# A selective-scan layer: three fp32r products for the chunk state, and a new order of the output addition and of ScalarE's first taps

## The chip, the cores and the metric

The kernel runs on one core of one Trainium2 chip. The metric is the device time of one execution in microseconds (us). TensorE is called PE in the rows, VectorE DVE, ScalarE ACT, GpSimd POOL and SyncE SP.

## What is computed

The input x has 2 sequences of 2048 tokens with 256 values each. It is normalised, goes through a state-space layer and, beside it, through a mixture of 32 experts, and both are added to x. The change touches the state-space layer alone:

```python
zxbcdt = hidden_states @ W_in                     # z, xBC, dt
xBC = silu(sum(xp[:, k:k + Ls, :] * conv_w[k] for k in range(4)) + conv_b)
x, Bt, Ct = split(xBC)                            # 64 heads of 64, state size 128
xdt = x * dt
Y_diag = einsum('bcln,bcsn,bhcls,bcshp->bclhp', Cc, Bc, Lmat, xdt)       # inside a chunk
states = einsum('bcln,bhcl,bclhp->bchpn', Bc, decay_states, xdt)        # what a chunk adds to the state
Y_off = einsum('bcln,bchpn,bhcl->bclhp', Cc, states_in, state_decay)    # from the state before
y = Y_diag + Y_off + x * D
yf = y * silu(z);  y = yf * rsqrt(mean(yf * yf) + eps) * norm_weight
out = x_in + y @ W_out + experts
```

## The kernel before, in words

Stages a to d (up to about 300 us) normalise the input, compute B, C, their products and dt, and run the experts. They are not touched. Stage e (`stage_e`, `scan`, from line 964) does the rest, and nearly all of the time is spent there.

Stage e walks through 8 turns of 32 steps. A step is one chunk of 128 tokens for one group of 8 heads (512 channels); 16 steps go through the 2048 tokens of a sequence, and a turn holds two groups. So 16 steps are one cycle: chunks 0 to 15 with one set of weights. During a cycle the weights of the next group are loaded and split into a high fp32r part (ScalarE, chunks 2 and 3 for z, 6 and 7 for the output, 10 and 11 for x) and a low part (GpSimd in chunks 2, 3, 10, 11 for z and x, VectorE in chunks 7 and 8 for the output). Products that are split so are done as three fp32r products (`PASSES`: high by high, high by low, low by high).

All five engines run the same loop, `step(G, n, sq)`, each with its own list written out by hand, and wait for each other by counting semaphores (`need`). An engine takes its list in order, so a wait holds up all that is behind it on that engine. The lists in one step n:

- PE (line 1803): transposes the x of step n+1 into tokens (`turn_x`, L1746), the product of C with the state (`from_state`, L1756), 16 small products inside the chunk (`in_chunk`, L1765), in even steps a decay product (L1736), the product of B with the decayed x, which is the state that the chunk adds (`state`, L1774, fp32), the first z pass (L1715), the transposition of y of the step before (`turn_y`, L1781), the other two z passes, in even steps a decay product, the x projection of step n+5 (L1699), the output product with the high part of y (`out_high`, L1795), a decay product, and the output product with the low part (`out_low`, L1800).
- VectorE (line 1623): the convolution taps 1 to 3 for step n+4, two tiles each (`tap_k`, L1530), the weighing of exp(decay) by CB^T (`weigh`, L1551; three per even step, one per odd step), xdt of step n+1 (L1537), y from the state and from the chunk (L1562, L1568), the new state (L1579), the low part of y transposed (L1586), and the addition of the output product to the sum in SBUF (`add_out`, L1597).
- ScalarE (line 1442), even step: the first tap of tile 0 (L1396), the exponential of a decay product (L1412), the first tap of tile 1, the copy of the x tokens (L1418), squares (L1440), another exponential, the high part of y (L1424), a third exponential. Odd step: one exponential, both first taps, silu of z, x copy, silu of x, squares, silu of x, high part of y, silu of z (L1408). Exponential and silu need different function tables, so each step has one table load.
- GpSimd (line 1320): the scaled old state Sd (L1323), the decayed x of step n+1 (L1314), x times D (L1318), y plus that (L1328), y times silu(z) (L1331), and in four chunks a low part of weights (L1301, L1307).
- SP issues the loads in the same rhythm.

Three buffers matter. The PSUM tile `psSO` is shared by the state product and the output products: the state product of step n waits for the addition of step n-1, and the high output product of step n waits for the new state of step n:

```python
            def out_high(G, n, inside=True):

                if inside:
                    need(pe, s_ok, n_st(G, n))
```

`psSeg` holds one decay product, so the next waits until the last is weighed (`m_ok`). The staging ring in SBUF has four slots; it carries x in units of 256 tokens at the start and at the change of sequence, and at the change of sequence also the finished sums of the first sequence and the residual, two slots for one pair of chunks.

Of the kernel before, what the change touches and what calls it, by code (L numbers as in the profile page):

```python
# [22 lines left out]
F32R = mybir.dt.float32r  # L23
# [940 lines left out]
def stage_e(nc, v):  # L964
# [10 lines left out]
    with ExitStack() as cx:  # L975
# [21 lines left out]
        xdt, xdec = two("xdt", [P, GH, HD]), two("xdec", [P, GH, HD])  # L997
# [80 lines left out]
def scan(nc, sem, v):  # L1078

    (ident, ssq, xn, CT, Btok, CBT, acc, wx, wz, wo, wst, gr, segR, segL, cacc, xs, zs, dec, xt, xdt, xdec, S, Sd, y, yT, junk, flat,  # L1080
     psX, psZ, psT, psSO, psSeg, psYo, psYd, STEPS, TURNS, SEGS, HH, TU, CREDIT, ring, ve, rt, r0) = (v[n] for n in (
         "ident ssq xn CT Btok CBT acc wx wz wo wst gr segR segL cacc xs zs dec xt xdt xdec S Sd y yT junk flat "
# [9 lines left out]
    tap0, x_ok, z_ok, exp_ok, xt_ok, yth_ok, sq_ok, wh_ok = act_sems = [s(n) for n in (  # L1092
        "tap0", "x_ok", "z_ok", "exp_ok", "xt_ok", "yth_ok", "sq_ok", "wh_ok")]
    tap, conv, xdt_ok, m_ok, u_ok, v_ok, s_ok, acc_ok, ytl_ok, wol_ok = dve_sems = [s(n) for n in (
        "tap", "conv", "xdt_ok", "m_ok", "u_ok", "v_ok", "s_ok", "acc_ok", "ytl_ok", "wol_ok")]
    xdec_ok, sd_ok, xD_ok, v2_ok, yf_ok, wl_ok = pool_sems = [s(n) for n in ("xdec_ok", "sd_ok", "xD_ok", "v2_ok", "yf_ok", "wl_ok")]
# [4 lines left out]
    u_in = [s(f"u_in{i}") for i in range(4)]  # L1101
# [27 lines left out]
    ring_x = lambda m: ring[m % 4][:, :].rearrange("p (k t) -> p k t", k=KT)  # L1129
    kept = lambda j: ring[2 * (j % 2)][:, :].rearrange("p (c d) -> p c d", d=HID)  # L1130
    ring_r = lambda j: ring[2 * (j % 2) + 1][:, :].rearrange("p (c d) -> p c d", d=HID)
    halves = [wst[:, 0:512], wst[:, 512:], flat(xdec[0]), flat(xdec[1]), flat(xdt[0]), flat(xdt[1])]
# [33 lines left out]
    with nc.Block() as block:  # L1166
        @block.sync
        def _(sp):
# [19 lines left out]
            def load_unit(b, m):  # L1188

                if b or m >= 4:  # L1190
                    sp.wait_ge(xl_ok, UNITS * b + m - 3)
                sp.dma_start(ring_x(m), v["xn_dram"][b][:, :, m * SEG:(m + 1) * SEG]).then_inc(u_in[m % 4], 16)

            def load_pair(j):
# [5 lines left out]
                need(sp, m_ok, 2 * at(G, n) + 2)  # L1200
                c = slice(2 * j, 2 * j + 2)
                sp.dma_start(CT[:, j * SEG:(j + 1) * SEG], v["ct_dram"][1][:, j * SEG:(j + 1) * SEG]).then_inc(pair_in[j], 16)
                sp.dma_start(Btok[:, c, :], v["btok_dram"][1][:, c, :]).then_inc(pair_in[j], 16)
                sp.dma_start(CBT[:, c, :], v["cbt_dram"][1][:, c, :]).then_inc(pair_in[j], 16)
# [27 lines left out]
            def turn(G, sq):  # L1232
                for m in range(SEGS):
# [5 lines left out]
                    load_seg(gi, a, min(sq + past, B - 1))  # L1239

# [12 lines left out]
                    if G == TURN_B - 1:  # L1253
                        if gl == 1:
                            load_unit(1, k)
                        if gl == 1 and k >= 2:
                            load_pair(k - 2)
                            keep_acc(k - 2)
                    if G == TURN_B:
# [3 lines left out]
                        if 2 <= m < 4:  # L1263
                            load_res(m - 2)
                        if 5 <= m < 5 + UNITS:
                            store_out(m - 5)
                        if 6 <= m < 12:
# [9 lines left out]
            load_unit(0, 2)  # L1277
            load_unit(0, 3)
            for i in range(2):
                sp.dma_start(halves[2 * KT + i].rearrange("p (t n) -> p t n", n=HID),  # L1280
                             W_out[i * 2 * P:(i + 1) * 2 * P, :].rearrange("(t p) n -> p t n", p=P)).then_inc(w0_in[2 * KT + i], 16)
            load_seg(0, 0, 0)
            load_seg(0, 1, 0)
            sp.dma_start(CBT[:, :, :], v["cbt_dram"][0]).then_inc(rest_in, 16)
# [585 lines left out]
```

## Time and profile before

| | us |
|---|---|
| time, median of 3 runs | 2597.42 (2596.14 to 2597.87) |
| the profiled execution's own time | 2597.59 |
| its span, first to last instruction | 2595.9 |
| PE busy | 2364.4 (91%) |
| VectorE busy | 2126.1 (82%) |
| ScalarE busy | 1743.6 (67%) |
| GpSimd busy | 1625.8 (63%) |

Busy times are those of the whole span. A matmul's end is modelled, and matmuls overlap, so the time that a group of matmuls takes is read from its start to the start of the next group. A row of a timeline gives the start in us from the span's start, the time from the start of the first to the end of the last instruction that it merges, the engine, the line, the operation, the tiles written and read, the shapes and the count, and in square brackets the idle time ahead of it with who ended it. Neighbouring instructions of one engine overlap at their ends by about 0.1 us, so the time that one takes in the queue is read from start to start as well.

### The profile page before, as it was taken

What the parts mean: (1) busy time and instruction counts of PE and PEld (TensorE: products, weight loads), DVE (VectorE), ACT (ScalarE), POOL (GpSimd) and SP (SyncE); (2) the same over time, 40 slices, a digit from 0 to 9 for tenths busy, and PEclk for the clock granted to TensorE, in tenths of its full rate; (3) what the DMA queues carried; (4) which work ended last, traced back from release to release, by engine and by line L of the source; (5) the groups of instructions that cost most, each with busy time, mean ns of one, the idle gap of its engine ahead of it and who ended that gap; (6) DMA issues with size and microseconds to landing.
All of it is one profiled execution on the core that took longest, in us unless ns stands there. A gap on an engine that the chain in (4) does not pass through costs nothing. (4 is left out here: it accounts for less than half of the span.)

```text
span 2595.9 us, 57513 instructions
## 1 busy us (share of the span) xinstructions
PE 2364.4 (91%) x20924; PEld 1873.1 (72%) x20924; DVE 2126.1 (82%) x4187; ACT 1743.6 (67%) x3177; POOL 1625.8 (63%) x1442
## 2 busy tenths in 40 slices
PE   3627489999999999999999999999999999999996
PEld 3625367777777777777777777777777777777775
DVE  7785379888888888888889888988888888888886
ACT  1414367777777777777777767677777777777775
POOL 3127456666767676766666666666666666666664
PEclk9959789999999999999999999999999999999998
DMA  5828660000000000000012111100000000000002
GB/s 176 315 68 219 157 132 15 16 19 16 20 16 11 12 24 12 24 11 24 12 47 68 51 39 53 54 12 22 12 24 11 24 12 24 12 23 13 16 19 67
DMA packets 97729, 123.60 MB, mean 48 GB/s; under 512 B 13392, under 2 KB 73834, under 8 KB 97002
## 3 DMA queue, kind: packets, MB, share of 16 engines
q1 hardware_dynamic: 81414, 97.78, 11.8%
q0 software_dynamic: 10256, 13.11, 3.1%
q10 hardware_dynamic: 5780, 9.02, 1.2%
q8 instruction: 171, 2.80, 0.5%
q14 instruction: 108, 0.88, 0.1%
HBM read 83.56 MB, written 44.71 MB: 49 GB/s over the span
## 5 line engine op out<-in xcount | busy, mean ns | idle before, releaser
L1314 POOL TENSOR_TENSOR xdec<-xdt,gr 128x512 f32<-128x512 f32 x257 | 268.2, 1044 | 734.9 <-DVE xdt L1537 662.9
L1530 DVE SCALAR_TENSOR_TENSOR conv<-psX,gr,conv 128x256 f32<-128x256 f32 x1548 | 659.5, 476 | 32.9 <-ACT conv L1396 32.5
L1412 ACT ACTIVATE psSeg<-psSeg 128x512 f32<-128x512 f32 x516 | 300.3, 582 | 410.8 <-PE psSeg L1736 408.7
L1765 PEld LDWEIGHTS psYd<-xdt,dec 128*64 128x64 f32 x8192 | 260.2, 138 | 184.8 <-issue 184.8
L1551 DVE TENSOR_TENSOR dec<-psSeg,CBT_e 128x512 f32<-128x512 f32 x516 | 351.9, 682 | 10.3 <-ACT psSeg L1412 9.2
L1331 POOL TENSOR_TENSOR y<-y,zs 128x512 f32<-128x512 f32 x256 | 332.7, 1299 | 20.1
L1328 POOL TENSOR_TENSOR y<-y,xt 128x512 f32<-128x512 f32 x256 | 330.5, 1291 | 0.0
L1597 DVE TENSOR_TENSOR acc<-acc,psSO 128x256 f32<-128x256 f32 x241 | 101.1, 420 | 250.5 <-PE psSO L1800 250.3
L1765 PE MATMUL psYd<-xdt,dec 128*64 128x64 f32 x8192 | 295.5, 225 | 0.0
L1396 ACT ACTIVATE conv<-psX,gr 128x256 f32<-128x256 f32 x516 | 276.6, 564 | 2.3 <-PE psX L1699 1.6
L1318 POOL TENSOR_TENSOR xt<-xt,gr 128x512 f32<-128x512 f32 x257 | 268.3, 1044 | 0.0
L1715 PE MATMUL psZ<-wz_hi,xn_hi 128*128 128x512 f32 x516 | 243.3, 552 | 17.2 <-ACT zs L1408 17.2
L1774 PE MATMUL psSO<-xdec,Btok_e 128*128 128x512 f32 x480 | 257.1, 617 | 0.6 <-DVE acc L1597 0.6
L1424 ACT CAST yT_hi<-psT 128x512 fp32r<-128x512 f32 x257 | 150.2, 585 | 150.8 <-PE psT L1781 150.8
L1756 PE MATMUL psYo<-S,CT_e 128*128 128x512 f32 x480 | 245.7, 594 | 0.0
L1699 PE MATMUL psX<-xn_hi,wx_hi 128*128 128x260 f32 x1036 | 220.9, 295 | 25.8 <-DVE xn_lo L1542 24.9
L1323 POOL TENSOR_TENSOR Sd<-S,gr 128x512 f32<-128x512 f32 x224 | 241.2, 1077 | 0.0
L1736 PE MATMUL psSeg<-segR,segL 91*128 91x256 bf16 x1034 | 204.4, 279 | 23.1 <-DVE dec L1551 21.3
L1699 PE MATMUL psX<-xn_lo,wx_hi 128*128 128x260 f32 x1036 | 209.1, 283 | 0.0
L1699 PE MATMUL psX<-xn_hi,wx_lo 128*128 128x260 f32 x1036 | 208.7, 283 | 0.0
L1699 PEld LDWEIGHTS psX<-xn_hi,wx_hi 128*128 128x128 f32 x1036 | 168.5, 190 | 38.9 <-issue 26.5
L1715 PEld LDWEIGHTS psZ<-wz_hi,xn_hi 128*128 128x128 f32 x516 | 95.9, 189 | 135.5 <-ACT zs L1408 65.9
(264 smaller groups left out, 5481.3 us busy)
## 6 DMA issues: line engine op xcount, KB each, us to landing
wexp<-in_w_expert SPq DMA_DIRECT2D x32, 384.0 KB, 4.3
wst<-in_L_attn_W_in ACTq DMA_DIRECT2D x16, 512.0 KB, 3.7
wst<-in_L_attn_W_out SPq DMA_DIRECT2D x16, 512.0 KB, 3.5
wst<-in_L_attn_W_in SPq DMA_DIRECT2D x16, 512.0 KB, 3.7
gr<-grp_dram SPq DMA_DIRECT2D x17, 272.0 KB, 2.8
grp_dram<-grp SPq DMA_DIRECT2D x1, 4352.0 KB, 17.3
odd_dram<-zrow SPq DMA_DIRECT2D x1, 4224.0 KB, 26.7
segL<-acs_dram SPq DMA_DIRECT2D x260, 12.0 KB
```

Source lines behind the costliest of these rows:

```text
L1314: nc.gpsimd.tensor_tensor(xdec[n % 2][:, :, :], xdt[n % 2][:, :, :], per_head(n, 2), ALU.mult).then_inc(xdec_ok, 1)
L1318: nc.gpsimd.tensor_tensor(xt[n % 2][:, :, :], xt[n % 2][:, :, :], bc_h(d), ALU.mult).then_inc(xD_ok, 1)
L1328: nc.gpsimd.tensor_tensor(y[n % 2][:, :, :], y[n % 2][:, :, :], xt[n % 2][:, :, :], ALU.add).then_inc(v2_ok, 1)
L1331: nc.gpsimd.tensor_tensor(flat(y[n % 2]), flat(y[n % 2]), zs[(n // SG) % 2][:, n % SG, :], ALU.mult).then_inc(yf_ok, 1)
L1396: nc.scalar.activation(cacc[q % 2][:, j, :], x_bank(G, q, j)[:, 0:SEG], ACT.Identity, scale=const(q, j, 0), bias=const(q, j, KC)).then_inc ...
L1412: nc.scalar.activation(psSeg[:, :, :], psSeg[:, :, :], ACT.Exp).then_inc(exp_ok, 1)
L1530: nc.vector.scalar_tensor_tensor(cacc[q % 2][:, j, :], x_bank(G, q, j)[:, k:k + SEG], const(q, j, k), cacc[q % 2][:, j, :], ALU.mult, ALU. ...
L1551: nc.vector.tensor_tensor(d, psSeg[:, :, :], CBT[:, chunk(n), :].unsqueeze(1).to_broadcast([P, HH, P]), ALU.mult).then_inc(m_ok, 1)
L1699: mm = nc.tensor.matmul(x_bank(G, q, j)[:, 0:SEG + KC], wx[w][:, k, c0:c0 + P], xn[x][:, k, t0:t0 + SEG + KC], start=(i == 0 and k == 0), ...
L1715: mm = nc.tensor.matmul(psZ[:, :], xn[x][:, k, t0:t0 + P], wz[gpar(n)][w][:, k, :], start=(i == 0 and k == 0), stop=(i == 2 and k == KT - 1))
L1765: mm = nc.tensor.matmul(psYd[t0:t0 + P // 2, h, :], dec[(n // SG) % 2][:, n % SG, h, t0:t0 + P // 2], xdt[n % 2][:, h, :], start=True, sto ...
L1774: nc.tensor.matmul(psSO[:, :], Btok[:, chunk(n), :], flat(xdec[n % 2]), start=True, stop=True).then_inc(st_mm, 1)
```

## The change

The state product becomes three fp32r products. For that B is kept in SBUF as a high and a low part, and the decayed x is computed once in fp32 (`xdf`, GpSimd), cast to its high part by ScalarE (`high_dec`) and reduced to its low part by GpSimd (`low_dec`, between the two operations on y). To make room, CB^T is held for 8 chunks in place of 16 and loaded piece by piece, the staging ring has two slots in place of four, and B arrives through two small buffers (`bst`), from which ScalarE and VectorE make its parts (`b_high`, `b_low`) in the first steps of each sequence. VectorE's `add_out` of step n moves to step n+1, behind both tiles of tap 1. ScalarE's two first taps of odd steps move ahead of the exponential. The start-up list on SP is reordered, and the first weights are staged in `xt` in place of `xdec`.

```diff
-        Btok, CBT = sb("Btok_e", [P, NC, NS]), sb("CBT_e", [P, NC, P])
+        Btok, CBT = sb("Btok_e", [P, 2, NC, NS], F32R), sb("CBT_e", [P, NC // 2, P])
...
-        ring = [sb(f"ring{i}", [P, 2 * HID]) for i in range(4)]
+        ring = [sb(f"ring{i}", [P, 2 * HID]) for i in range(2)]
...
-        xdt, xdec = two("xdt", [P, GH, HD]), two("xdec", [P, GH, HD])
+        xdt = two("xdt", [P, GH, HD])
+        xd, xdf = hi_lo("xd", [P, GH, HD]), sb("xdf", [P, GH, HD])
+        bst = two("bst", [P, 2, NS])
...
             def load_unit(b, m):
 
-                if b or m >= 4:
-                    sp.wait_ge(xl_ok, UNITS * b + m - 3)
-                sp.dma_start(ring_x(m), v["xn_dram"][b][:, :, m * SEG:(m + 1) * SEG]).then_inc(u_in[m % 4], 16)
+                if b or m >= 2:
+                    sp.wait_ge(xl_ok, UNITS * b + m - 1)
+                sp.dma_start(ring_x(m), v["xn_dram"][b][:, :, m * SEG:(m + 1) * SEG]).then_inc(u_in[m % 2], 16)
...
+            def load_b(b, j):
+
+                if b or j >= 2:
+                    sp.wait_ge(bl_ok, UNITS * b + j - 1)
+                sp.dma_start(bst[j % 2][:, :, :], v["btok_dram"][b][:, 2 * j:2 * j + 2, :]).then_inc(b_in[j % 2], 16)
+
+            def load_cbt(M):
+
+                if M >= 4:
+                    need(sp, m_ok, 4 * (M - 3))
+                j = M % UNITS
+                sp.dma_start(CBT[:, 2 * (M % 4):2 * (M % 4) + 2, :], v["cbt_dram"][M // (SEGS * TURN_B)][:, 2 * j:2 * j + 2, :]).then_inc(cbt_in[M % 4], 16)
...
-                if j >= 2:
-                    sp.wait_ge(o_out[j % 2], 16 * (j // 2))
-                sp.dma_start(kept(j), pair_rows(v["acc_dram"], j)).then_inc(u_in[2 * (j % 2)], 16)
-                sp.dma_start(ring_r(j), pair_rows(res_dram, j)).then_inc(u_in[2 * (j % 2) + 1], 16)
+                if j >= 1:
+                    sp.wait_ge(o_out[(j - 1) % 2], 16 * ((j - 1) // 2 + 1))
+                sp.dma_start(kept(j), pair_rows(v["acc_dram"], j)).then_inc(u_in[0], 16)
+                sp.dma_start(ring_r(j), pair_rows(res_dram, j)).then_inc(u_in[1], 16)
...
                 need(pool, xdt_ok, at(G, n) + 1)
-                need(pool, st_mm, n_st(G, n - 2))
-                nc.gpsimd.tensor_tensor(xdec[n % 2][:, :, :], xdt[n % 2][:, :, :], per_head(n, 2), ALU.mult).then_inc(xdec_ok, 1)
+                need(pool, xdl_ok, at(G, n))
+                nc.gpsimd.tensor_tensor(xdf[:, :, :], xdt[n % 2][:, :, :], per_head(n, 2), ALU.mult).then_inc(xdec_ok, 1)
+
+            def low_dec(G, n):
+
+                need(pool, xdh_ok, at(G, n) + 1)
+                nc.gpsimd.tensor_tensor(xd[lo][:, :, :], xdf[:, :, :], xd[hi][:, :, :], ALU.subtract).then_inc(xdl_ok, 1)
...
                 nc.gpsimd.tensor_tensor(y[n % 2][:, :, :], y[n % 2][:, :, :], xt[n % 2][:, :, :], ALU.add).then_inc(v2_ok, 1)
+                low_dec(G, n + 1)
                 need(pool, v2_ok, at(G, n) + 1)
...
+            low_dec(0, 0)
 
             pool.dma_start(v["res_dram"][0:TOK, :], v["odd_dram"][0:TOK, :], accum_op=ALU.add,
...
+            def high_dec(G, n):
+
+                need(act, xdec_ok, at(G, n) + 1)
+                need(act, st_mm, n_st(G, n - 1))
+                nc.scalar.copy(xd[hi][:, :, :], xdf[:, :, :]).then_inc(xdh_ok, 1)
+
+            def b_high(b, j):
+
+                act.wait_ge(b_in[j % 2], 16 * (UNITS // 2 * b + j // 2 + 1))
+                if b:
+                    need(act, st_mm, n_st(TURN_B - 1, NC + 2 * j + 1))
+                nc.scalar.copy(Btok[:, 0, 2 * j:2 * j + 2, :], bst[j % 2][:, :, :]).then_inc(bh_ok, 1)
...
                     decay(G, n + 3, 0)
+                    high_dec(G, n + 1)
...
                 else:
-                    decay(G, n + 2, 1)
                     first_tap(G, n + 4, 0)
                     first_tap(G, n + 4, 1)
+                    decay(G, n + 2, 1)
                     silu_z(G, n + 1)
...
                     silu_z(G, n + 2)
+                    high_dec(G, n + 1)
...
+            def b_low(b, j):
+
+                dve.wait_ge(bh_ok, UNITS * b + j + 1)
+                nc.vector.tensor_tensor(Btok[:, 1, 2 * j:2 * j + 2, :], bst[j % 2][:, :, :], Btok[:, 0, 2 * j:2 * j + 2, :], ALU.subtract).then_inc(bl_ok, 1)
...
                 tap_k(G, n + 4, 1)
+                if at(G, n) > 0:
+                    add_out(G, n - 1)
                 if even:
                     weigh(G, n + 2, 0)
...
-                add_out(G, n)
+                if G == 0 and n < 2 * (UNITS - 2) and even:
+                    b_low(0, 2 + n // 2)
+                if G == TURN_B - 1 and n >= NC + 2 and even:
+                    b_low(1, n // 2 - NC // 2 - 1)
...
-                need(pe, xdec_ok, at(G, n) + 1)
+                if n % 2 == 0 and (G == 0 and n < NC or new_seq(G, n)):
+                    pe.wait_ge(bl_ok, UNITS * (G // TURN_B) + n // 2 + 1)
+                need(pe, xdl_ok, at(G, n) + 1)
                 need(pe, acc_ok, at(G, n))
-                nc.tensor.matmul(psSO[:, :], Btok[:, chunk(n), :], flat(xdec[n % 2]), start=True, stop=True).then_inc(st_mm, 1)
+                for i, (w, x) in enumerate(PASSES):
+                    mm = nc.tensor.matmul(psSO[:, :], Btok[:, w, chunk(n), :], flat(xd[x]), start=(i == 0), stop=(i == 2))
+                mm.then_inc(st_mm, 1)
```

## Rows read from the trace of the kernel before

**Rows 1.** Stage table of a steady stretch: busy time of each engine, clock, DMA

```profile
core 0: us, PE busy (x) PEld busy (x) DVE busy (x) ACT busy (x) POOL busy (x), PEclk, DMA share, GB/s
352.00:1459.00 1107.00, 1090.77 (x9952) 862.58 (x9950) 949.06 (x1820) 817.24 (x1484) 744.43 (x656) 1.00 0.09 26
```

**Rows 2.** PE's timeline, first x transposition of steps 15, 1, 3, 5, 11, 13

```profile
895.54 0.60 PE L1746 MATMUL psT<-ident,xs 128*128 128x128 f32 x4
...
912.12 0.60 PE L1746 MATMUL psT<-ident,xs 128*128 128x128 f32 x4
...
929.23 0.60 PE L1746 MATMUL psT<-ident,xs 128*128 128x128 f32 x4
...
946.53 0.60 PE L1746 MATMUL psT<-ident,xs 128*128 128x128 f32 x4
...
999.65 0.60 PE L1746 MATMUL psT<-ident,xs 128*128 128x128 f32 x4
...
1016.76 0.60 PE L1746 MATMUL psT<-ident,xs 128*128 128x128 f32 x4
```

**Rows 3.** PE's timeline inside step 15 (first row) and steps 11 and 12

```profile
898.73 0.73 PE L1715 MATMUL psZ<-wz_hi,xn_hi 128*128 128x512 f32 x2 [0.65 <-ACT zs L1408]
...
1002.12 1.12 PE L1774 MATMUL psSO<-xdec,Btok_e 128*128 128x512 f32 x2
...
1003.54 0.60 PE L1781 MATMUL psT<-ident,y 128*128 128x128 f32 x4
...
1004.45 0.63 PE L1715 MATMUL psZ<-wz_hi,xn_lo 128*128 128x512 f32 x2
1004.92 0.40 PE L1699 MATMUL psX<-xn_hi,wx_hi 128*128 128x260 f32 x2
...
1010.73 1.02 PE L1774 MATMUL psSO<-xdec,Btok_e 128*128 128x512 f32 x2
...
1012.05 0.60 PE L1781 MATMUL psT<-ident,y 128*128 128x128 f32 x4
...
1015.09 0.64 PE L1795 MATMUL psSO<-wo_hi,yT_hi 128*128 128x256 f32 x4
```

**Rows 4.** ScalarE's timeline, steps 12 (first and second tap) and 13 (exponential)

```profile
1005.92 0.57 ACT L1396 ACTIVATE conv<-psX,gr 128x256 f32<-128x256 f32 x1
...
1008.29 0.56 ACT L1396 ACTIVATE conv<-psX,gr 128x256 f32<-128x256 f32 x1
...
1016.48 0.58 ACT L1412 ACTIVATE psSeg<-psSeg 128x512 f32<-128x512 f32 x1 [2.06 <-PE psSeg L1736]
```

**Rows 5.** ScalarE's timeline at the end of step 3 and the start of step 4

```profile
934.87 0.62 ACT L1408 ACTIVATE zs<-psZ 128x512 f32<-128x512 f32 x1
935.35 0.64 ACT L1371 CAST wz_hi<-wst 128x512 fp32r<-128x512 f32 x1
935.86 0.60 ACT L1396 ACTIVATE conv<-psX,gr 128x256 f32<-128x256 f32 x1
```

**Rows 6.** VectorE's timeline, end of step 11 and step 12

```profile
1008.23 0.42 DVE L1597 TENSOR_TENSOR acc<-acc,psSO 128x256 f32<-128x256 f32 x1 [1.48 <-PE psSO L1800]
1008.56 0.87 DVE L1530 SCALAR_TENSOR_TENSOR conv<-psX,gr,conv 128x256 f32<-128x256 f32 x2
1009.35 0.68 DVE L1551 TENSOR_TENSOR dec<-psSeg,CBT_e 128x512 f32<-128x512 f32 x1
1009.95 1.65 DVE L1530 SCALAR_TENSOR_TENSOR conv<-psX,gr,conv 128x256 f32<-128x256 f32 x4
...
1014.15 0.68 DVE L1579 TENSOR_TENSOR S<-psSO,Sd 128x512 f32<-128x512 f32 x1
```

**Rows 7.** Instructions by line, 352 to 2575 us, GpSimd: busy us, mean ns

```profile
L1301 POOL TENSOR_TENSOR wz_lo<-wst,wz_hi 128x512 fp32r<-128x512 f32 x32 | 41.2, 1289 | 0.0
```

**Rows 8.** Timelines of VectorE and GpSimd in step 7

```profile
970.66 2.57 DVE L1604 SCALAR_TENSOR_TENSOR wo_lo<-wst,gr,wo_hi 128x256 fp32r<-128x256 f32 x2
...
971.61 1.34 POOL L1331 TENSOR_TENSOR y<-y,zs 128x512 f32<-128x512 f32 x1
```

**Rows 9.** DMA issues: count, KB each, median us from issue to landing

```profile
out<-ring SPq DMA_DIRECT2D x8, 256.0 KB, 2.2
```

More of the change, by code:

```diff
@@ L1100, in scan @@
     acc_out = [s(f"acc_out{i}") for i in range(2)]
-    u_in = [s(f"u_in{i}") for i in range(4)]
+    u_in = [s(f"u_in{i}") for i in range(2)]
     pair_in = [s(f"pair_in{j}") for j in range(NC // 2)]
@@ L1128, in scan @@
     unit = lambda a, m: a[:, :, KC - 1 + m * SEG:KC - 1 + (m + 1) * SEG]
[L1129 to L1132, printed above, removed]
+    ring_x = lambda m: ring[m % 2][:, :].rearrange("p (k t) -> p k t", k=KT)
+    kept = lambda j: ring[0][:, :].rearrange("p (c d) -> p c d", d=HID)
+    ring_r = lambda j: ring[1][:, :].rearrange("p (c d) -> p c d", d=HID)
+    halves = [wst[:, 0:512], wst[:, 512:], flat(xt[0]), flat(xt[1]), flat(xdt[0]), flat(xdt[1])]
     w0_parts = [[w[p][:, k, :] for p in (hi, lo)] for w in (wx, wz[0]) for k in range(KT)]
@@ L1239, in turn @@
                     load_seg(gi, a, min(sq + past, B - 1))
+                    if SEGS * G + m + 3 < SEGS * TURNS:
+                        load_cbt(SEGS * G + m + 3)
+                    if G == 0 and m < 6:
+                        load_b(0, m + 2)
+                    if G == 0 and m < 2:
+                        load_unit(0, 6 + m)
                     gl, k = m // (SEGS // 2), m % (SEGS // 2)
@@ L1281, in _ @@
                              W_out[i * 2 * P:(i + 1) * 2 * P, :].rearrange("(t p) n -> p t n", p=P)).then_inc(w0_in[2 * KT + i], 16)
+            load_unit(0, 2)
+            load_unit(0, 3)
             load_seg(0, 0, 0)
             load_seg(0, 1, 0)
-            sp.dma_start(CBT[:, :, :], v["cbt_dram"][0]).then_inc(rest_in, 16)
+            for m in range(3):
+                load_cbt(m)
             sp.dma_start(CT[:, :], v["ct_dram"][0]).then_inc(rest_in, 16)
-            sp.dma_start(Btok[:, :, :], v["btok_dram"][0]).then_inc(rest_in, 16)
-            for m in range(4, UNITS):
+            load_b(0, 0)
+            load_b(0, 1)
+            for m in range(4, 6):
                 load_unit(0, m)
@@ L1457, in step @@
                         unit_high(0, 4 + n // 2)
+                    if G == 0 and n < 2 * (UNITS - 2):
+                        b_high(0, 2 + n // 2)
+                    if G == TURN_B - 1 and n >= NC + 2:
+                        b_high(1, n // 2 - NC // 2 - 1)
+                    if G == TURN_B and n == 0:
+                        b_high(1, UNITS - 1)
                     decay(G, n + 3, 0)
+                    high_dec(G, n + 1)
                     if G == TURN_B and n == 2:
@@ L1510, in _ @@
                     decay(0, n, j)
+            high_dec(0, 0)
+            b_high(0, 0)
+            b_high(0, 1)
             turns(act, step)
@@ L1544, in weigh @@
             def weigh(G, n, j):
-                if new_seq(G, n) and n % SG == 0 and j == 0:
-                    dve.wait_ge(pair_in[chunk(n) // 2], 48)
+                if n % SG == 0 and j == 0:
+                    M = at(G, n) // 2
+                    if M < SEGS * TURNS:
+                        dve.wait_ge(cbt_in[M % 4], 16 * (M // 4 + 1))
                 need(dve, exp_ok, 2 * at(G, n) + j + 1)
@@ L1675, in _ @@
                     weigh(0, n, j)
+            b_low(0, 0)
+            b_low(0, 1)
             turns(dve, step)
+            add_out(TURNS - 1, STEPS - 1)
             y_low(TURNS, 0)
```

40 lines of the change are left out of this document (21 added, 19 removed).

## The prediction

> **What bounds the kernel now.** I read the stage table first, then PE's timeline over one cycle of 16 steps, then ScalarE's, VectorE's and GpSimd's timelines for the same steps. In the steady stretch PE is busy 1090.8 of 1107 us at a granted clock of 1.00, VectorE 949, ScalarE 817, GpSimd 744 [rows 1]. The 256 steps alternate, so I count in pairs, an odd step and the even one behind it, from the first x transposition of the odd step (T = 0). The pair 11-12 takes 1016.76 - 999.65 = 17.11 us [rows 2]; the pairs 1-2, 5-6 and 13-14 look the same. PE issues these without a gap. But it is close: the state addition that releases the high output products ends at 1014.15 + 0.68 = 1014.83, and they start at 1015.09 [rows 3, 6]. The pair 3-4 shows what lies right behind PE. There ScalarE has one more cast, 0.51 us from its start to the next, ahead of the first tap of the even step, which comes 935.86 - 929.23 = 6.63 us after T instead of 1005.92 - 999.65 = 6.27, and the pair takes 946.53 - 929.23 = 17.30 [rows 2, 4, 5]. So a chain runs beside PE: z products (odd step), ScalarE's silu, first tap, table load, exponential, second tap; VectorE's taps, weighing, the four other taps, xdt, y, new state; high output products. From that first tap to the next T it takes 946.53 - 935.86 = 10.67 us. It has under 0.2 us of slack per pair. Everything follows from this.
>
> **The products.** The fp32 product of B and decayed x becomes three fp32r products of 512 columns. The price is the last z pass, two fp32r products of that width in 1004.92 - 1004.45 = 0.47, so 0.235 each [rows 3]. State product and first z pass then take 5 x 0.235 = 1.18, where the odd step now needs 1003.54 - 1002.12 = 1.42 and the even one 1012.05 - 1010.73 = 1.32. PE alone would save 0.24 + 0.14 = 0.38 per pair: 16.73. Upper bound of the cost: no cheaper than now, so 0.1 less in the odd step only, the difference between the two, which is the wait for zs.
>
> **ScalarE.** Per step it gets one cast of 128x512 to fp32r; the row is the same cast of weights, 0.51 from start to start [rows 5], and its whole duration of 0.64 is the upper bound. In the even step it fits into waits. In the odd step it stands behind the silu of z and ahead of the even step's first tap, in the chain. The odd first taps move ahead of the exponential, into an idle 2.06 us [rows 4]; they are off the path, and the table load, silu and x copy of the odd step come about 1 us sooner. The silu of the next z then waits for PE only: the z products end at 1004.45 + 0.63 - 999.65 = 5.43 now, 5.19 after. So: silu at 5.23, cast at 5.71 (0.48 on, as in the pair 3-4), first tap at 6.22. That is where it stands now (6.27): the gain of PE pays for the cast.
>
> **VectorE.** The addition of the output product, which takes 1008.56 - 1008.23 = 0.33 in the queue, today waits 1.48 us for PE and comes first in the even step [rows 6]. It goes behind both first taps. In odd steps this gives about 1 us to everything behind it, none of it on the path. In even steps the second tap must wait for ScalarE's, which still stands behind the table load and the exponential (1008.29 + 0.56 = 1008.85 now [rows 4]). So VectorE idles as before, and the addition now stands behind that wait, ahead of the weighing: 0.33 on the chain. The sixteen low parts of B (VectorE, with two SBUF inputs) and their casts lie in the even tails of the first steps of each sequence; I take zero, and up to 5 us in all if the tails fill.
>
> **The base pair** is then 6.22 + 10.67 + 0.33 = 17.22, against 17.11: +0.11, and PE waits for the state.
>
> **GpSimd.** One subtraction per step, 1.29 us by the low part of the weights [rows 7], between the two operations on y. It has (1107 - 744) / 128 steps = 2.8 us free per step [rows 1], and the high part that it needs is done before. The gated y comes 1.25 later, still ahead of its transposition. What remains is the scaled state Sd behind it, which after the change ends some 3.2 us after T in the odd step. VectorE wants xdt there at 2.7: addition at 0.2, 0.33; weighing, 0.60; four taps, 1.6 [rows 6]. Two operations on SBUF do not run side by side here: two low parts of W_out on VectorE took 2.57 us from 970.66, and the second ended 0.28 after GpSimd's multiplication (971.61 + 1.34) [rows 8], while taps with one operand in PSUM take 0.87 for two of that size [rows 6]. Xdt never meets GpSimd in the present trace. In plain odd steps the delay of 0.5 us finds slack. In steps 3 and 11 GpSimd also has a weight part in front, and I get decayed x, and by it the cast, 0.3 late: +0.6 per 16 steps. Bounds: nothing, or 1.0 where Sd goes first each time (1.6 late less 0.6 of slack).
>
> The rule in the Trainium skill, SBUF — State Buffer, Who interferes with whom, says the same more sharply: a VectorE instruction with two SBUF inputs and a GpSimd instruction that reads SBUF exclude each other, and the second blocks until the first is done. By that rule the sum is the one here; if VectorE shared without loss it would be 10 us lower.
>
> **Other pairs.** 3-4 has the extra cast with the new one in front: 17.22 + 0.51 = 17.73, +0.43. Pairs 7-8 and 9-10 carry other casts and low parts now as after: +0.11 each. In 15-0 PE waits 0.65 for zs [rows 3]; with the earlier table load that goes. But the decay product then waits for the weighing behind the same late tap: no state product, so silu at 4.7 (ScalarE's own pace), first tap 5.7, second tap on VectorE 8.7, addition and weighing done 10.1, and 6.1 more to the next T: 912.12 - 895.54 = 16.58 [rows 2] becomes some 16.27, -0.31.
>
> **Transfers.** CB^T comes in pieces of 128 KB, three pairs ahead, with engines 9% busy [rows 1]. The staging ring shrinks to one pair at the end of the first sequence: the store, 2.2 us [rows 9], and a load of the same size behind it are within the 8.5 us to the next use, so nothing; a late one costs its lateness at most seven times, some 10 us. At the start two unit loads wait for the low part in front of them, with the decay rows, B, C and CB^T behind them in SP's queue; what hides them is the first projections, and I take 1 us at most. On GpSimd the first subtraction comes ahead of the issue of the joining transfer, which is needed only at the end of the first sequence.
>
> **The sum**, per 16 steps: six pairs x 0.11 = 0.66, +0.43, -0.31, +0.6: 1.38, times 16 = 22 us. The profiled execution took 2597.59 (span 2595.9), 0.2 over the median shown; 2597.6 + 22 = 2620.
>
> **Rivals.**
> *Faster: PE stays the bound.* If ScalarE's new cast finds room in the odd step, so that the first tap comes at 5.7 or sooner, the chain is 16.7, and the pair falls to PE's 16.73. That half a microsecond decides. Six pairs x -0.38, 3-4 about -0.1 and 15-0 -0.31 make -2.7 per cycle: -43 us, 2555. For it: the whole calculation turns on 0.5 us in 17. Against it: the silu ahead of the cast needs the end of z, and the pair 3-4 shows that one cast there lengthens a pair. Chance 0.25.
> *Slower than forecast: the port.* Sd goes ahead of xdt in steps 3 and 11, and decayed x comes a microsecond late: +1 in place of +0.3 there, 2642. This is that rule of the Trainium skill (SBUF — State Buffer, Who interferes with whom) at its worst order. For it: rows 8. Against it: there VectorE got in between two GpSimd operations. Chance 0.10.
> *The three products are no cheaper than one fp32 product.* z ends 0.14 later than I take, so each pair is 0.14 longer: +17, 2637. Against it: the z passes. Chance 0.08.
>
> **Numbers.** Forecast 2620, chance 0.57; its own bounds (cast 0.51 to 0.64, lock 0 to 0.6, tails) give 2600 to 2640. The range 2582 to 2650 leaves out most of the faster rival and a little above. About 0.2% (5 us) is what a measurement tells from no change. Slower by more: 0.85 of the forecast and both slower rivals, 0.66. Within: 0.11. Faster: the rest of the first rival and a sliver of the forecast, 0.23.
>
> **What the new profile would show.** If right: PE idle ahead of the high output products in even steps, released by the new state, in nearly every pair; ScalarE's table load at T + 6.8 as now; VectorE's wait moved from the addition to the second even tap; begin of z no longer waiting for zs; pairs of 17.2. Wrong: pairs near 16.7 with PE gapless; the idle time ahead of the state product and named by GpSimd (its subtraction late); xdt lengthened above 0.68 in plain odd steps with a stall behind it; a tail of stores in the first steps of the last four turns.

## The result and the profile after

The changed kernel takes 2633.47 us (median of 4 runs, 2633.18 to 2635.39) against 2596.78 for the kernel before on the same chip: a ratio of 1.0142, 95% interval 1.0130 to 1.0154, some 37 us slower. The profiled execution has a span of 2631.7 us against 2595.9.

First the steady stretch. The stage table, six cycles of 16 steps (96 steps):

```profile
core 0: us, PE busy (x) PEld busy (x) DVE busy (x) ACT busy (x) POOL busy (x), PEclk, DMA share, GB/s
493.86:1330.62 836.76, 811.38 (x7557) 664.87 (x7556) 712.91 (x1356) 671.80 (x1201) 677.00 (x589) 1.00 0.09 25
```

In [rows 1] PE was busy in 98.5% of the stretch; here it is 97.0% (811.38 of 836.76), at the same granted clock of 1.00, the 2.4 GHz level. PE has less to do and waits more. GpSimd went from 67% to 81%, by the subtraction that it got.

PE's timeline, first x transposition of steps 15, 1, 3, 5, 11, 13 and 15, which answers to [rows 2]:

```profile
904.75 0.60 PE L1820 MATMUL psT<-ident,xs 128*128 128x128 f32 x4
...
921.01 0.60 PE L1820 MATMUL psT<-ident,xs 128*128 128x128 f32 x4
...
938.28 0.60 PE L1820 MATMUL psT<-ident,xs 128*128 128x128 f32 x4
...
956.07 0.60 PE L1820 MATMUL psT<-ident,xs 128*128 128x128 f32 x4
...
1009.67 0.60 PE L1820 MATMUL psT<-ident,xs 128*128 128x128 f32 x4
...
1026.92 0.60 PE L1820 MATMUL psT<-ident,xs 128*128 128x128 f32 x4
...
1044.18 0.60 PE L1820 MATMUL psT<-ident,xs 128*128 128x128 f32 x4
```

Differences of these starts: pair 15-0 takes 16.26 (before 16.58), 1-2 17.27, 3-4 17.79 (before 17.30), 11-12 17.25 and 13-14 17.26 (before 17.11). The odd step fell from 8.37 to 8.20, the even one grew from 8.72 to 9.07.

Why the even step grew is on the timelines of the pair 13-14 (T = 1026.92). ScalarE:

```profile
1032.22 0.60 ACT L1441 ACTIVATE zs<-psZ 128x512 f32<-128x512 f32 x1 [0.33 <-PE psZ L1789]
1032.71 0.61 ACT L1451 CAST xd_hi<-xdf 128x512 fp32r<-128x512 f32 x1
1033.22 0.57 ACT L1429 ACTIVATE conv<-psX,gr 128x256 f32<-128x256 f32 x1
1033.81 1.28 ACT L1445 ACT_TABLE_LOAD   x1
...
1035.60 0.56 ACT L1429 ACTIVATE conv<-psX,gr 128x256 f32<-128x256 f32 x1
```

VectorE:

```profile
1027.12 0.42 DVE L1662 TENSOR_TENSOR acc<-acc,psSO 128x256 f32<-128x256 f32 x1
...
1029.63 0.87 DVE L1595 TENSOR_TENSOR xdt<-xt,gr 128x512 f32<-128x512 f32 x1
...
1036.19 0.48 DVE L1588 SCALAR_TENSOR_TENSOR conv<-psX,gr,conv 128x256 f32<-128x256 f32 x1 [1.88 <-ACT conv L1429]
1036.59 0.41 DVE L1662 TENSOR_TENSOR acc<-acc,psSO 128x256 f32<-128x256 f32 x1
1036.92 0.68 DVE L1616 TENSOR_TENSOR dec<-psSeg,CBT_e 128x512 f32<-128x512 f32 x1
...
1041.67 0.68 DVE L1644 TENSOR_TENSOR S<-psSO,Sd 128x512 f32<-128x512 f32 x1
```

PE, the odd step's three state products with the z pass behind them, the even step's first one and its transposition of y, and the even step's end:

```profile
1029.39 0.50 PE L1851 MATMUL psSO<-xd_hi,Btok_e 128*128 128x512 f32 x1
1029.72 0.40 PE L1851 MATMUL psSO<-xd_lo,Btok_e 128*128 128x512 f32 x1
1029.96 0.40 PE L1851 MATMUL psSO<-xd_hi,Btok_e 128*128 128x512 f32 x1
1030.19 0.63 PE L1789 MATMUL psZ<-wz_hi,xn_hi 128*128 128x512 f32 x2
1030.66 0.60 PE L1859 MATMUL psT<-ident,y 128*128 128x128 f32 x4
...
1037.80 0.48 PE L1851 MATMUL psSO<-xd_hi,Btok_e 128*128 128x512 f32 x1
...
1039.05 0.60 PE L1859 MATMUL psT<-ident,y 128*128 128x128 f32 x4
...
1041.86 0.40 PE L1773 MATMUL psX<-xn_hi,wx_lo 128*128 128x260 f32 x2
1042.41 0.74 PE L1873 MATMUL psSO<-wo_hi,yT_hi 128*128 128x256 f32 x4 [0.15 <-DVE S L1644]
```

The silu of z waits for PE, the cast stands behind it and puts the first tap at T + 6.30. VectorE waits 1.88 for the second tap, then does the addition (0.33 to the next start) and only then the weighing. The new state is ready at 1042.35 and the high output products start at 1042.41, 0.55 after the last projection pass instead of the 0.24 that a pass takes. In the odd step the addition waits for nothing (1027.12).

So much for the steady part: a cycle of 16 steps takes 139.45 where it took 138.19 (means over 11 cycles alike), +1.26, or 20 us over the kernel. The other 16 us lie in the four cycles in which the operands of a sequence come in: the first one, and those around the change of sequence. Differences of PE's step starts, after less before: first 16 steps +5.6; last 16 steps before the change of sequence +10.7; the two cycles behind it +3.1 and +0.9. Less the steady 1.26 in each, that is 15.3. (The start-up ahead of them is 1.0 shorter and the end 1.4 longer.)

VectorE's timeline at the end of step 2 of the first cycle shows the largest part of what makes them long, with GpSimd's beside it:

```profile
375.77 0.82 DVE L1605 TENSOR_TENSOR xn_lo<-ring,xn_hi 128x512 fp32r<-128x512 f32 x1
376.52 1.49 DVE L1600 TENSOR_TENSOR Btok_e<-bst,Btok_e 128x256 fp32r<-128x256 f32 x1
377.93 0.86 DVE L1588 SCALAR_TENSOR_TENSOR conv<-psX,gr,conv 128x256 f32<-128x256 f32 x2
378.71 0.40 DVE L1662 TENSOR_TENSOR acc<-acc,psSO 128x256 f32<-128x256 f32 x1
```

```profile
376.00 1.72 POOL L1345 TENSOR_TENSOR xd_lo<-xdf,xd_hi 128x512 fp32r<-128x512 f32 x1
377.68 1.46 POOL L1363 TENSOR_TENSOR y<-y,zs 128x512 f32<-128x512 f32 x1
```

The low part of B, 256 elements a partition, takes 1.49 us and ends 0.29 after the GpSimd subtraction that ran when it began (376.00 + 1.72 = 377.72). The odd step's taps and addition come later by it, and PE's state product waits for that addition. The worst such place is step 25 of the turn before the change of sequence, PE's timeline:

```profile
1419.70 0.63 PE L1851 MATMUL psSO<-xd_hi,Btok_e 128*128 128x512 f32 x1 [2.86 <-DVE acc L1662]
```

Not all of this wait is B's. Ahead of B's part VectorE has two more low parts there, one of the output weights (1.97) and one of x (1.77), and the kernel before has them too (1.95 and 1.53). The step took 10.38 before and takes 12.68 now; with B's part elsewhere (x9 below) it takes 10.62.

### The profile page after: what moved, and what is told of

Read it like the earlier page. It is cut to its first block and busy times, and to the rows that moved or that the text cites. A ratio compares the mean times of both kernels' runs of the same rounds, so it can differ in the third digit from the quotient of the medians.

```text
span 2631.7 us, 58932 instructions
## 1 busy us (share of the span) xinstructions
PE 2351.0 (89%) x21164; PEld 1925.4 (73%) x21164; DVE 2166.9 (82%) x4203; ACT 1916.0 (73%) x3450; POOL 1952.6 (74%) x1699
## 5 line engine op out<-in xcount | busy, mean ns | idle before, releaser
L1340 POOL TENSOR_TENSOR xdf<-xdt,gr 128x512 f32<-128x512 f32 x257 | 268.4, 1044 | 454.9 <-DVE xdt L1595 443.1
L1616 DVE TENSOR_TENSOR dec<-psSeg,CBT_e 128x512 f32<-128x512 f32 x516 | 351.2, 681 | 11.4 <-ACT psSeg L1445 11.2
L1345 POOL TENSOR_TENSOR xd_lo<-xdf,xd_hi 128x512 fp32r<-128x512 f32 x257 | 341.6, 1329 | 9.8 <-ACT xd_hi L1451 9.8
L1354 POOL TENSOR_TENSOR Sd<-S,gr 128x512 f32<-128x512 f32 x224 | 247.7, 1106 | 0.0
L1851 PE MATMUL psSO<-xd_hi,Btok_e 128*128 128x512 f32 x480 | 211.8, 441 | 12.9 <-DVE acc L1662 9.4
L1873 PE MATMUL psSO<-wo_hi,yT_hi 128*128 128x256 f32 x1028 | 178.9, 296 | 30.7 <-DVE S L1644 25.9
L1595 DVE TENSOR_TENSOR xdt<-xt,gr 128x512 f32<-128x512 f32 x257 | 201.2, 783 | 0.7 <-ACT xt L1464 0.5
```

Source lines behind the costliest of these rows:

```text
L1340: nc.gpsimd.tensor_tensor(xdf[:, :, :], xdt[n % 2][:, :, :], per_head(n, 2), ALU.mult).then_inc(xdec_ok, 1)
L1345: nc.gpsimd.tensor_tensor(xd[lo][:, :, :], xdf[:, :, :], xd[hi][:, :, :], ALU.subtract).then_inc(xdl_ok, 1)
L1354: nc.gpsimd.tensor_tensor(Sd[:, :, :], S[n % 2][:, :, :], per_head(n, 3), ALU.mult).then_inc(sd_ok, 1)
L1616: nc.vector.tensor_tensor(d, psSeg[:, :, :], CBT[:, chunk(n) % (NC // 2), :].unsqueeze(1).to_broadcast([P, HH, P]), ALU.mult).then_inc(m_o ...
```

## The experiments

Step lengths below are from one first x transposition to the next on PE's timeline; "a cycle" is 16 steps, the mean of 11 in which no sequence starts. For the comparison: before 138.19, after 139.45. Each ratio is to the kernel before, run on the same chip; its medians there were 2597.19 (x1 to x4), 2598.57 (x6 to x10) and 2597.45 (y1 to y3).

### One part at a time

**x1: the addition goes back to the end of its step**, the rest stays changed.

```diff
                 tap_k(G, n + 4, 1)
-                if at(G, n) > 0:
-                    add_out(G, n - 1)
                 if even:
...
+                add_out(G, n)
```

> Only the addition goes back to the end of its step; split, cast and ScalarE's new order stay. Theory (a chain of ScalarE's cast, table load and second tap, then VectorE's addition and weighing, sets the even step): the addition's 0.33 us leaves the chain, pairs fall from 17.27 to 16.94 us, 128 pairs give about -42 us: 2591 us, range 2583 to 2603. Rival (the shared SBUF port: VectorE's xdt, lengthened to 0.9 to 1.1 us behind GpSimd, and GpSimd's longer row set the pace): the place of the addition does not matter, 2633 us, 5 either way. Rival (the loss lies only at the two starts of sequences): 2633 as well.

Measured 2606.05, ratio 1.0033 (1.0023 to 1.0042). Plain pairs are 8.20 + 8.74 = 16.94, as the chain without the addition's 0.33 gives. The time missed the expected range, 2583 to 2603, mainly because steps 3 and 11 grow from 8.20 to 8.64; the pair 15-0 also gains 0.15 only. VectorE's and GpSimd's timelines of step 11 (T = 1002.46):

```profile
1005.95 1.33 DVE L1595 TENSOR_TENSOR xdt<-xt,gr 128x512 f32<-128x512 f32 x1
...
1008.60 0.68 DVE L1644 TENSOR_TENSOR S<-psSO,Sd 128x512 f32<-128x512 f32 x1
```

```profile
1005.68 1.06 POOL L1354 TENSOR_TENSOR Sd<-S,gr 128x512 f32<-128x512 f32 x1
```

GpSimd began the scaled state 0.27 ahead of xdt, which then took 1.33 instead of 0.68; the new state, 0.65 late, holds up the high output products. Two steps behind, with no weight part ahead of Sd, the same xdt takes 0.68.

**x2: the two new orders on the kernel before, without the split.**

> The kernel before with the two new orders alone: addition behind both first taps, ScalarE's odd first taps ahead of the exponential; the fp32 product, the full buffers and no cast. Theory (the chain): without the cast the first even tap comes at about 6.1 us after the pair's start, plus 10.67 and 0.33: 17.1 against 17.09, so 2597 us, 8 either way. Rival (the new orders are a gain in themselves and the split is the loss): PE no longer waits for zs, 0.1 per odd step and more at chunk 0: 2575 to 2585 us. Rival (the orders are the loss): 2620 and more.

Measured 2596.22, ratio 0.9993 (0.9983 to 1.0002). A cycle takes 138.47, +0.28, and the cycles at the change of sequence are 1.5 and 2.8 shorter. The orders alone do nothing that can be told from no change. That is the expected time, but in part by luck: plain pairs take 17.20 where 17.1 was expected, and the cycles at the change of sequence make up for it.

**x3: the split with both old orders.**

> The three fp32r products with cast and subtraction, the small buffers, and both orders as in the kernel before. Theory (the chain): ScalarE's odd row is packed again, the silu of z starts at 5.6 us, cast 6.1, first even tap 6.6, plus 10.67 without the addition: 17.3 per pair, the same as the changed kernel, 2633 us, 10 either way. Rival (the port): xdt then starts 1 us later in the odd step and meets GpSimd's scaled state less, so the time falls to about 2600 us. Rival (the order of the addition alone is the loss): 2591 us.

Measured 2635.54, ratio 1.0143 (1.0126 to 1.0160), with plain pairs of 17.29, as the chain has it; neither rival's time came.

**x7: the changed kernel with ScalarE's old order in odd steps**, the exponential ahead of the first taps.

```diff
-                    first_tap(G, n + 4, 0)
-                    first_tap(G, n + 4, 1)
                     decay(G, n + 2, 1)
+                    first_tap(G, n + 4, 0)
+                    first_tap(G, n + 4, 1)
                     silu_z(G, n + 1)
```

> The addition stays behind the first taps, ScalarE's odd step gets its old order (the exponential ahead of both first taps). Theory (ScalarE's order has to carry the later addition: first even tap, then the chain of 10.67, then 0.33): with the old order the pair is 17.28 already with the addition in its old place, and the addition puts 0.33 on it: pairs of about 17.6, some 142 for 16 steps, 2665 us (2650 to 2680). Rival (the two orders don't meet on one chain): the time of the changed kernel, 2633 us, within 5.

Measured 2681.97, ratio 1.0318 (1.0300 to 1.0335): two us over the expected range, pairs of 17.62 as worked out. Four kernels with the split so make a table (ratio to before; cycle):

```
                        addition at the end    addition behind the taps
exponential first       1.0143   139.82        1.0318   142.54
first taps first        1.0033   137.54        1.0142   139.45
```

The moved addition costs 1.9 us a cycle with ScalarE's new order and 2.7 with the old; ScalarE's new order gains 2.3 and 3.1. Of the three parts, the split lengthens the kernel, ScalarE's order takes that back and more (a steady cycle of 137.54 is below the 138.19 of before), and the addition spoils it again.

**x6: the addition behind the taps in odd steps only.**

```diff
+                if even and at(G, n) > 0:
+                    add_out(G, n - 1)
                 tap_k(G, n + 4, 1)
-                if at(G, n) > 0:
+                if not even:
                     add_out(G, n - 1)
```

> The addition stands behind the first taps in odd steps only; in even steps it stands ahead of them. Theory (the even step's addition is on the bounding chain, the odd step's is what holds the state product back from its early start): odd steps stay at 8.20 as in the changed kernel and even ones go back to 8.74 as with the addition put back, so a plain pair takes 16.94; steps 3 and 11, which took 8.64 with the addition put back, return to 8.20; 16 steps take about 136.9 instead of 139.45, 13 times, and the starts of the two sequences keep their surplus of about 20: 2597 to 2600 us. Rival 1 (both additions matter alike, the pair goes half the way back): pairs of 17.1, 138.2 for 16 steps, 2617 us. Rival 2 (the surplus at the starts comes from the additions too): 2580 us.

Measured 2596.02, ratio 0.9989 (0.9979 to 0.9998). Plain pairs of 16.94 (11-12 17.08), steps 3 and 11 at 8.20, a cycle of 136.99: the theory's numbers, and the time is 1 us under its range. Against x1 the odd step's late addition is worth 0.44 in each of those two steps, but the even step behind gives half of that back: 0.2 for the pair, 0.55 for a cycle. The even step's late addition costs 2.46 a cycle (139.45 less 136.99), more than the whole steady loss.

### ScalarE's cast

**x4: the cast ahead of the silu of z in every odd step** of the changed kernel.

```diff
                     y_high(G, n)
-                    silu_z(G, n + 2)
                     high_dec(G, n + 1)
+                    silu_z(G, n + 2)
```

> The changed kernel, with ScalarE's cast of the decayed x ahead of the silu of z in odd steps (it now stands behind it). Theory (the chain): the cast fills the 0.33 us in which ScalarE waits for z and the first even tap comes 0.44 us sooner; in steps 3 and 11 the decayed x comes late and the silu waits for it, 0.5 us later. Per 16 steps 6 x -0.44 + 2 x 0.5 = -1.6 us: about -26 us, 2607 us, range 2598 to 2620. Rivals (the port, or the starts of sequences): no effect, 2633 us, 5 either way.

Measured 2646.90, ratio 1.0185 (1.0168 to 1.0202): a miss. Pairs 5-6 and 13-14 gain 0.22, 1-2 gains 0.14 and 7-8 0.43, but 3-4, 9-10 and 11-12 lose 0.46, 0.48 and 0.47. That is +0.37 a cycle, some 6 of the 13 us; most of the rest lies in the four cycles at the starts, each 1.7 to 3.9 longer. ScalarE's timeline in step 9 (T = 994.48):

```profile
1000.77 0.62 ACT L1451 CAST xd_hi<-xdf 128x512 fp32r<-128x512 f32 x1 [0.62 <-POOL xdf L1340]
1001.30 0.59 ACT L1441 ACTIVATE zs<-psZ 128x512 f32<-128x512 f32 x1
```

Where the decayed x comes late the cast waits for it, and now the silu waits behind the cast. In the changed kernel the silu of that step starts at T + 5.59 (996.96 less 991.37), here at T + 6.82. One order for all steps does not pay; the step decides.

### The starts of the sequences

**x9: the low part of B (13 of the 16) at the end of odd steps**, where VectorE waits for the second tap.

```diff
-                if G == 0 and n < 2 * (UNITS - 2) and even:
+                if G == 0 and n < 2 * (UNITS - 2) and not even:
                     b_low(0, 2 + n // 2)
-                if G == TURN_B - 1 and n >= NC + 2 and even:
+                if G == TURN_B - 1 and n >= NC + 2 and not even:
                     b_low(1, n // 2 - NC // 2 - 1)
```

> VectorE's low part of B moves from the end of even steps, where it adds 1.26 to 1.49 us to a chain that bounds them, to the end of odd steps, where VectorE then waits 1.7 to 1.8 us for the second even tap. Theory: the first 16 steps go from 144.4 to about 140, the 16 steps in which the second sequence is loaded from 150.6 to about 146; the rest stands: 2625 us (2621 to 2628). Rival (ScalarE's casts of B and of the units bound those steps): no gain, 2633 us. Rival 2 (the odd tail has no room, the first even taps come late): slower, 2638 us or more.

Measured 2623.58, ratio 1.0091 (1.0074 to 1.0107), 10 us less (8.9 by the profiled spans). The first cycle falls from 144.40 to 140.49, the one ahead of the change of sequence from 150.58 to 146.46. VectorE at the end of step 1 of the first cycle:

```profile
366.42 1.15 DVE L1600 TENSOR_TENSOR Btok_e<-bst,Btok_e 128x256 fp32r<-128x256 f32 x1
367.50 0.47 DVE L1588 SCALAR_TENSOR_TENSOR conv<-psX,gr,conv 128x256 f32<-128x256 f32 x1
368.75 0.48 DVE L1588 SCALAR_TENSOR_TENSOR conv<-psX,gr,conv 128x256 f32<-128x256 f32 x1 [0.78 <-ACT conv L1429]
```

The subtraction lies in the wait for the second tap, of which 0.78 is left. ScalarE's casts of B stayed where they were, so it was not they that bounded these steps.

**x10: SP issues the second sequence's loads ahead of the weights' loads.** In its loop over segments the blocks for the turns around the change move ahead of the loads of constants, out-projection weights and x weights.

> SP issues the loads of the second sequence's units, the saved accumulator and the residual ahead of the weights' loads and their waits, in its loop over segments. Theory (three single long steps at the change of sequence come from loads behind the wait of a weight load): step 20 of the turn before the change goes from 11.2 to about 9.6 and step 21 of the turn after it from 11.2 to about 9; together 3 to 5 us less, 2629 us (2627 to 2631). Rival (the ring of two instead of four buffers is what those steps wait for, whatever the order of issue): no change, 2633 us within 2.

Measured 2640.39, ratio 1.0155 (1.0138 to 1.0172): a miss as a time. The two steps named did become short (step 20 9.35, step 21 of the next turn 8.20, both 11.2 before the edit). In the changed kernel ScalarE waits in step 20 for x, and VectorE at the end of step 20 of the next turn for the residual:

```profile
1373.71 0.62 ACT L1479 CAST xn_hi<-ring 128x512 fp32r<-128x512 f32 x1 [2.37 <-DMA ring<-xn_dram]
```

```profile
1675.80 0.48 DVE L1686 SCALAR_TENSOR_TENSOR ring<-ring,f_r 128x256 f32<-128x256 f32 x1 [3.69 <-DMA ring<-res_dram]
```

SP had issued the load of x, and the store that the residual's load waits for, only behind a weight load that itself waited for its buffer. Its wait ahead of the first of the two:

```profile
SPq L1183 <- POOL wz_lo L1327: 11.4, 1, 11.4
```

With the order changed and the ring still at two slots both waits are gone, so the ring alone was not their cause. But step 10 of the turn after the change takes 21.18 instead of 9.35. ScalarE's timeline:

```profile
1585.48 0.62 ACT L1421 CAST wx_hi<-wst 128x512 fp32r<-128x512 f32 x1 [10.22 <-DMA wst<-in_L_attn_W_in]
```

SP's waits in that stretch (line, releaser, us in total, times, longest):

```profile
SPq L1246 <- DVE ring L1686: 9.1, 1, 9.1
SPq L1233 <- DMA out<-ring: 2.1, 1, 2.1
```

The x weights were now behind a store's and a residual load's wait, and all of ScalarE behind the x weights.

### Joined

**y1: x6 and x9 together, with SP's order of x10 except that the x weights keep their place ahead.**

> Three edits together: the addition behind the first taps in odd steps only (pairs of 16.94, 137.0 for 16 steps), the low part of B at the end of odd steps (8 to 10 us less at the starts), and SP's loads of the second sequence's units, the saved accumulator and the residual ahead of the out-projection's weights and the constants, but behind the load of the x weights. Theory: the three gains lie in different steps and add up: 2596 less 9 less 3 to 5 is 2583 us (2579 to 2588), and step 10 of the turn after the change, which took 21.2 us when the x weights came behind the stores, is back at 9 to 10. Rival (long steps at the change of sequence have a second cause right behind the first, so gains there don't add): 2590 us or more.

Measured 2580.70, ratio 0.9932 (0.9918 to 0.9945). The step that took 21.18 in x10 takes 9.01. The gains add up. Above steady cycles, the four at the starts now hold 1.9 more than in the kernel before; in the changed kernel they hold 15.3 more.

**y2: y1, and the cast ahead of the silu of z in chunks 1, 5, 7 and 13 only**, where the decayed x is early.

```diff
                     y_high(G, n)
+                    if chunk(n) in (1, 5, 7, 13):
+                        high_dec(G, n + 1)
+                        silu_z(G, n + 2)
+                    else:
-                    silu_z(G, n + 2)
-                    high_dec(G, n + 1)
+                        silu_z(G, n + 2)
+                        high_dec(G, n + 1)
```

> As the joined kernel, and in chunks 1, 5, 7 and 13 ScalarE casts the decayed x ahead of its silu of z. Theory (in these steps the cast's 0.48 is on the chain that sets the even step): pairs 1-2, 5-6, 7-8 and 13-14 go from 16.94 by 0.2 each to the 16.73 that TensorE's own work takes, 0.8 for 16 steps, 12 to 13 us in all: 2571 us (2567 to 2577). Rival (the first even tap, not the cast, holds the chain once the addition stands ahead of it): the joined kernel's time within 3. Rival 2 (the silu of z comes too late for GpSimd's gate): slower by 5 or more.

Measured 2569.43, ratio 0.9892 (0.9877 to 0.9907): the fastest, 28 us under the kernel before. The gain is split otherwise than expected: pairs 1-2, 5-6 and 13-14 gain 0.1 each instead of 0.2, 7-8 gains 0.43. Its steady stretch, stage table as above:

```profile
487.81:1305.05 817.24, 805.85 (x7556) 664.73 (x7555) 712.49 (x1356) 669.37 (x1201) 677.35 (x589) 1.00 0.09 26
```

PE is busy in 98.6%. In pairs 5-6 its timeline has no gap, and they take 16.82 (the mean of 11), 0.27 less than before: PE is the bound again, and its own work for a pair is 0.09 above the 16.73 of the prediction.

**y3: y1, with the parts of B that fall in chunk 7 moved to chunk 9** and those behind them two steps on.

> As the joined kernel, but the parts of B that fell in chunk 7, where VectorE's odd end holds a low part of the out-projection's weights (1.97 us), wait for chunk 9, and those after them move on by two steps too. Theory: the step after chunk 7 goes from 10.6 to 9.6 in the first 16 steps and the turn before the change: 2 us less than the joined kernel, 2581 us (2577 to 2586). Rival (SP, which loads the next part only when the last is done, comes late with what stands behind it): the joined kernel's time or up to 5 more.

Measured 2598.45, ratio 1.0004 (0.9995 to 1.0013): the rival's mechanism, at more than its price. The step behind chunk 7 goes from 10.64 to 9.52 as the theory has it, but step 10 goes to 17.48 in the first cycle and to 21.07 ahead of the change of sequence. SP's waits, first cycle:

```profile
SPq L1216 <- DVE Btok_e L1599: 7.7, 1, 7.7
```

SP waits 7.7 us for a part of B to be free, with the load of the x weights behind that wait, as in x10.

## Why the prediction was right, and where it was not

The forecast was 2620, the range 2582 to 2650, the chance of slower 0.66; it came out at 2633, on the forecast's side and nearer to its upper bound. That it lies within the forecast's own bounds, 2600 to 2640, is in part luck. Of the 13 us between 2620 and 2633, the base pairs hold some +6, GpSimd's lock some -10 and the starts some +16.

**The base pair: right as a mechanism, a little short as a size.** Forecast 17.22 (silu at 5.23, cast 5.71, tap 6.22, then 10.67 + 0.33); measured 17.26, with the silu at 5.30, cast 5.79, tap 6.30 and 10.96 from there. The 0.07 at the start is the products: three were priced at 0.235 each, 0.70, and take 1030.19 - 1029.39 = 0.80 in the odd step, the first of them 0.33. Against the pair of before, +0.17 instead of +0.11, six times a cycle. All the signs that were to speak for it came: high output products released by the new state in the even steps of six pairs of eight (in 7-8 and 15-0 the decay product waits for VectorE's weighing instead), the wait on the second tap, the table load at T + 6.9, no wait of the begin of z. x1 and x6 take the 0.33 out and the pair falls by as much.

**Pairs 3-4 and 15-0: right.** Forecast 17.73 and 16.27, measured 17.78 and 16.25. In 15-0 (T = 904.75) the steps of the chain came as worked out as well: silu at 4.71, first tap 5.70, second tap on VectorE 8.70, weighing done 10.11, and the decay product waits for it:

```profile
914.92 0.39 PE L1810 MATMUL psSeg<-segR,segL 91*128 91x256 bf16 x2 [1.00 <-DVE dec L1616]
```

**GpSimd's lock: the term of 0.6 a cycle was mis-sized; it is nil in this kernel.** The lock itself is there: xdt takes 0.78 in the mean where it took 0.68 (257 times), 0.87 in step 13, 1.10 in step 11. But in step 11 it starts at T + 2.71, GpSimd has the decayed x done at 1015.40, and ScalarE casts it at 1015.45, right behind a silu that waits for PE anyway. It fits by 0.05. With the addition back at the end of its step (x1) xdt starts 0.8 later and the same lock lengthens steps 3 and 11 by 0.44. The Trainium skill, SBUF — State Buffer, section Who interferes with whom, has an operation of VectorE with two SBUF inputs wait out a GpSimd operation that reads SBUF; the traces agree, with 1.33 us against 0.68 for xdt and 1.49 against 0.41 for B's low part. Whether anyone waits for the delayed operation is a matter of this kernel's chain, and there the forecast was off. The rival built on it (2642) did not occur in the steady steps.

With both, the cycle came out at +1.26 where the sum has +1.38: the base pairs' surplus and the absent lock nearly cancel, which is luck.

**The starts of the sequences: the step that failed.** "I take zero" for B's low parts in the even tails ("up to 5 us in all if the tails fill"), and nothing for the staging ring. Measured are some 16 us. x9 puts 10 of them on B's low parts alone. The 5 us are a price of their own size, sixteen times about 0.3, though the lock that was weighed for xdt was just as due there: GpSimd runs without a pause in even tails, and the parts took 1.48 in the median of 16 instead of 0.41. Also, the odd steps behind these tails have no slack on VectorE once a tail fills: the taps, the addition and PE's state product follow. The moved addition is not the reason: with it back in its old place (x1) the four cycles hold 16.3 instead of 15.3, and without the split (x2) they are shorter than before. SP's queue has most of the rest: step 20 of the turn before the change waited 2.4 us for a unit whose load stood behind a weight load's wait, and step 21 of the next turn waited 3.7 for a residual, whose load waits for a store that stood behind such a wait, as the ring of two has one place where four buffers had two (more places were not tried). x10 takes 1.8 and 3.0 off these two steps; y1 beats x6 by 15 us, of which x9 explains 10. "Within the 8.5 us, so nothing" counted the transfers and left out the wait in front of them in the queue; the bound of some 10 us behind it held, as one residual came late and cost 3.0. What is left of the last 6 us beyond these two steps was not measured by itself.

**The rivals.** PE as the bound (2555) needed the first tap at 5.7; it came at 6.3. y2 shows what that rival was worth: with the cast in the right place in four steps, the addition out of the even chain and the loads cleared, 2569. The three products no cheaper than one: no, state product and first z pass take 1030.66 - 1029.39 = 1.27 in the odd step, against 1.42 before [rows 3] and the 1.18 that I took, and in the even step 1039.05 - 1037.80 = 1.25 against 1.32. Of the 0.38 per pair that the forecast has PE save here, 0.22 came.

## What to carry to other kernels

Where steps alternate between two limits, price and make a change of order for each kind by itself: the same addition cost 0.33 a pair behind the even taps, and behind the odd ones it was worth 0.2 in three pairs of eight. Look at the few steps where buffers are filled as closely as at the steady ones: here they held 16 of 36 us. A load that is "early enough" is so only if nothing that waits stands in front of it in its queue; twice a move that looked harmless (SP's order in x10, the place of B's parts in y3) brought the x weights late and made one step 8 to 12 us longer.

## What the runs showed of the hardware that was not expected

- A subtraction of 256 elements a partition with both inputs in SBUF took 0.41 us alone and 1.48 in the median of its 16 executions, beside a GpSimd that runs without pauses; moved to another place in the step it took 1.15 (median). It is priced by the GpSimd operation that runs when it starts: in all 15 executions that began beside GpSimd arithmetic it ended 0.28 to 0.29 us after that operation, whatever its own length came to (0.55 to 1.49), and in the 15 of x9 as well.
- The first of the three fp32r state products takes 0.33 from its start to the next where the others take 0.23 to 0.24; the first projection pass behind a bf16 product shows the same (0.32 instead of 0.24). Its cause was not tried.
- A stall of PE can cost more than its length. After the 2.86 us idle ahead of 1419.70 the granted clock was 0.52 over the next 3.3 us, the 1.2 GHz level, and the state products took 0.43 each. Not every stall does this: behind 2.26 us idle ahead of 1677.55 the granted clock stayed at 1.00. Stage table of the stretch ahead of that step, and of the two behind the stall:

```profile
1405.00:1415.00 10.00, 9.27 (x85) 7.38 (x84) 9.90 (x18) 7.38 (x16) 7.51 (x7) 1.00 0.01 2
1419.70:1423.00 3.30, 3.30 (x10) 2.71 (x11) 3.22 (x7) 0.71 (x2) 0.60 (x1) 0.52 0.48 153
1423.00:1427.00 4.00, 4.00 (x31) 3.72 (x31) 2.21 (x4) 3.04 (x6) 4.00 (x5) 0.97 0.03 6
```
